# Projections of raw tokens by centred weights in plain f32, with the norm's scale at the eviction, instead of three-pass products of normalised tokens

### Which function is being tuned?

```python
def _apply_kernel(x, orf):
    m, d_k = orf.shape
    proj = jnp.einsum('bhld,md->bhlm', x, orf) / d_k ** 0.25
    norm = jnp.sum(x * x, axis=-1, keepdims=True) / (2.0 * math.sqrt(d_k))
    return (jnp.exp(proj - norm) + EPS) / math.sqrt(m)

# token weighting: h = tanh(x@W1+b1); softmax of h@W2+b2 over one step, times x; text: rows of a table
h = concatenate([tok(x), txt_w[x_txt]], axis=1)
# attention on _layernorm(h), then a residual
q = split(x @ Wq.T + bq)
k = split(x @ Wk.T + bk)
v = split(x @ Wv.T + bv)
q_phi = _apply_kernel(q, orf)
k_phi = _apply_kernel(k, orf)
kv = jnp.einsum('bhlm,bhld->bhmd', k_phi, v)
ksum = jnp.sum(k_phi, axis=2)
num = jnp.einsum('bhlm,bhmd->bhld', q_phi, kv)
den = jnp.einsum('bhlm,bhm->bhl', q_phi, ksum)
out = (num / den[..., None]) @ Wo.T + bo
# second norm, then a low-rank feed-forward: gelu((x@U1)@V1+b1)@U2@V2+b2, and a residual
```

### Which lines change?

The mean of each weight column is taken out of the weights by a product with a constant matrix (1/256) and a subtraction on DVE, since projecting a centred row equals projecting the row by centred weights. TensorE then multiplies the raw transposed columns of x, as loaded, by the centred weights in plain f32, for keys and values together (512 columns of output, rows as partitions). DVE applies the row's scale and adds the bias while it evicts. Keys and queries are transposed afterwards; ACT and DVE split them and ACT squares them, POOL takes the low part of all squares. Key sums come from four products with ones per tile in the bank of the value sums. Biases arrive as single rows and are spread by TensorE, the epsilon of the queries moves from DVE to POOL, the high part of V1 from POOL to ACT. The text tile has its own small projection, and the loads and the lists are reordered. The core of the diff (of the last list, only the new order is shown):

```diff
+PROJECTIONS = [("kv", 0), ("kv", 1), ("kv", 2), ("kv", 3), ("kv", 4), ("kv", 5), ("txt", 8), ("q", 0), ("q", 1), ("kv", 6), ("kv", 7)]
...
+TURNS = [0, 1, 2, "txt", "q", 3]
...
+SCORES = [("k", 0), ("k", 1), ("k", 2), ("k", 3), ("k", 4), ("k", 5), ("k", 8), ("q", 0), ("q", 1), ("q", 2), ("k", 6), ("k", 7), ("q", 3)]
...
+            sp.dma_start(kvw[:], kv_w).then_inc(kv_in, 16)
             load_cols(0)
             load_rows(0)
             load_cols(1)
             load_rows(1)
-            load_rows(OWN)
-            sp.dma_start(keyw[:], key_w).then_inc(key_in, 16)
+            sp.dma_start(orfw[:], orf_w).then_inc(orf_in, 16)
             load_cols(2)
-            sp.dma_start(valw[:], val_w).then_inc(val_in, 16)
+            sp.dma_start(qryw[:], qry_w).then_inc(qry_in, 16)
             load_cols(3)
-            sp.dma_start(orfw[:], orf_w).then_inc(orf_in, 16)
+            load_rows(2)
             load_rows(3)
+            sp.dma_start(tbias[:], txt_b).then_inc(txtb_in, 16)
             sp.dma_start(outw[:], out_w).then_inc(out_in, 16)
-            sp.dma_start(qryw[:], qry_w).then_inc(qry_in, 16)
             sp.dma_start(restw[:], rest_w).then_inc(rest_in, 16)
...
+            def squares_lo(e):
+                pool.wait_ge(sq_hi_ready, T_OF[e] + 1)
...
+                elif e == "q":
+                    ins = nc.gpsimd.tensor_tensor(qsq[:, 1, :, 0:CHUNK], sqq[:], qsq[:, 0, :, 0:CHUNK].bitcast(F32), ALU.subtract)
+                else:
+                    ins = nc.gpsimd.tensor_tensor(ksq[:, e % 2, 1], sqk[:, e % 2], ksq[:, e % 2, 0].bitcast(F32), ALU.subtract)
+                ins.then_inc(sq_lo_ready, 1)
...
+            def query_eps(s):
+                pool.wait_ge(phi_ready, TURN_OF["q", s] + 1)
+                nc.gpsimd.tensor_scalar(qphi[:, query_pairs(s), 0:N2], qphi[:, query_pairs(s), 0:N2], KERNEL_EPS, None, ALU.add).then_inc(qphi_ready, 1)
...
+            rstd(0, chunk_cols(0))
             pool.wait_ge(quad_hi, 1)
             nc.gpsimd.tensor_tensor(quad[:, 1], orf_scaled[:], quad[:, 0].bitcast(F32), ALU.subtract).then_inc(quad_ready, 1)
...
+            squares_lo(3)
+            query_eps(0)
+            query_eps(1)
+            query_eps(2)
+            pool.wait_ge(v1_hi, 1)
+            query_eps(3)
+            nc.gpsimd.tensor_tensor(v1[:, 1], v1_raw, v1[:, 0].bitcast(F32), ALU.subtract).then_inc(v1_ready, 1)
...
+            def evacuate(e):
+                act.wait_ge(turned, T_OF[e] + 1)
+                if e in (2, 3):
+                    act.wait_ge(sq_lo_ready, T_OF[e - 2] + 1)
+                    act.wait_ge(scores_done, TURN_OF["k", CHUNK_TILES[e - 2][-1]] + 1)
+                if e == "txt":
...
+                raw = sqq[:] if e == "q" else sqk[:, e % 2]
+                square = qsq[:, 0, :, 0:CHUNK] if e == "q" else ksq[:, e % 2, 0]
+                high = qs[:, 0, :, 0:CHUNK] if e == "q" else ks[:, e % 2, 0]
+                nc.scalar.activation(raw, turned_chunk(), ACT.Square).then_inc(sq_ready, 1)
+                act.wait_ge(sq_ready, T_OF[e] + 1)
+                nc.scalar.activation(square, raw, ACT.Copy).then_inc(sq_hi_ready, 1)
+                nc.scalar.activation(high, turned_chunk(), ACT.Copy).then_inc(hi_ready, 1)
...
+            def centre():
+                dve.wait_ge(kv_in, 16)
+                dve.wait_ge(mean_done, 1)
+                for k in range(KD):
+                    nc.vector.tensor_tensor(wkv[:, k, :], wkv_raw[:, k, :], ps[:, MEAN_BANK[0], 0:2 * D], ALU.subtract).then_inc(centred, 1)
...
-            def normalise(c):
-                if c >= 2:
-                    dve.wait_ge(xln_turned, c - 1)
-                for t, g in enumerate(CHUNK_TILES[c]):
-                    r = ROWS[g]
-                    ins = nc.vector.tensor_scalar(xln[0:r, c % 2, t, :], xh[0:r, g, :], mv[0:r, g, 0:1], sc[0:r, g:g + 1],
-                                                  ALU.subtract, ALU.mult)
-                ins.then_inc(xln_ready, 1)
...
+            def project(e):
+                kind, g = e
+                dve.wait_ge(proj_done, USE_OF[e] + 1)
+                bank = proj_bank(e)
+                if kind == "kv":
+                    if g == 0:
+                        dve.wait_ge(bias_ready, 1)
+                    ins = nc.vector.scalar_tensor_tensor(out=kvt[:, g, :], in0=ps[:, bank, 0:2 * D], scalar=sc[:, g:g + 1], in1=bkv,
+                                                         op0=ALU.mult, op1=ALU.add)
...
+                ins.then_inc(proj_ready, 1)
+            def turned_lo(e):
+                dve.wait_ge(hi_ready, T_OF[e] + 1)
...
+                    ins = nc.vector.tensor_tensor(ks[:, e % 2, 1], turned_chunk(), ks[:, e % 2, 0].bitcast(F32), ALU.subtract)
+                ins.then_inc(lo_ready, 1)
+            centre()
             image_statistics(0)
-            then(image_statistics(1))
             logits(0)
             weights(0)
-            scales(P, chunk_cols(0))
-            dve.wait_ge(x_in[OWN], 16)
-            row_statistics(IMG_CHUNK[OWN][:1])
+            scales(chunk_cols(0))
+            image_statistics(1)
+            scaled(0, chunk_cols(0))
+            project(("kv", 0))
+            project(("kv", 1))
             logits(1)
-            scaled(0, P, chunk_cols(0))
-            normalise(0)
             weights(1)
-            scales(P, chunk_cols(1))
...
-            dve.wait_ge(ksum_ready, POOL_SUMS)
-            for g in range(POOL_SUMS, G):
-                r = ROWS[g]
-                dve.wait_ge(phi_ready, TURN_OF["k", g] + 1)
-                nc.vector.tensor_tensor(ksum[0:r, :], ksum[0:r, :], kphi[0:r, slot(g)].rearrange("p k m -> p (k m)"), ALU.add).then_inc(ksum_late_ready, 1)
-                dve.wait_ge(ksum_late_ready, g - POOL_SUMS + 1)
-            query_eps(0)
...
             dve.wait_ge(rest_in, 16)
-            dve.wait_ge(ksum_done, 1)
-            nc.vector.scalar_tensor_tensor(out=kvm[:, KD:2 * KD, :], in0=halves(ps[:, KSUM_BANK, 0:KD * P]),
+            dve.wait_ge(kv_done, G)
+            nc.vector.scalar_tensor_tensor(out=kvm[:, KD:2 * KD, :], in0=halves(ps[:, SUM_BANK, KD * P:2 * KD * P]),
                                            scalar=KERNEL_EPS * L, in1=both(mask), op0=ALU.add, op1=ALU.mult).then_inc(kvm_ready, 1)
-            dve.wait_ge(kvm_ready, 1)
-            for hh in range(KD):
-                nc.vector.tensor_scalar(kvb[:, hh, :], kvm[:, KD + hh, :], bvc[:, hh:hh + 1], None, ALU.mult)
-            query_eps(1)
-            dve.wait_ge(kv_done, G)
-            then(nc.vector.tensor_tensor(kvn[:], halves(ps[:, KV_BANK, 0:KD * P]), both(mask), ALU.mult))
-            nc.vector.tensor_tensor(kvm[:, 0:KD, :], kvn[:], kvb[:], ALU.add).then_inc(kvm_ready, 1)
-            query_eps(2)
-            query_eps(3)
+            nc.vector.tensor_tensor(kvm[:, 0:KD, :], halves(ps[:, SUM_BANK, 0:KD * P]), both(mask), ALU.mult).then_inc(kvm_ready, 1)
...
+            def keep_busy(columns, bank=IDLE_BANK):
+                for _ in range(columns // P):
+                    nc.tensor.matmul(ps[:, bank, 0:P], ones[:], ones[:], start=True, stop=True)
+            def spread_bias(i):
+                n = min(2 * D, width(ROW_COLS) - 2 * D * i)
+                nc.tensor.matmul(ps[:, BIAS_BANK[i], 0:n], ones[0:1, :], brow[0:1, 2 * D * i:2 * D * i + n], start=True, stop=True).then_inc(bias_done, 1)
+            def mean_of(raw, dst):
+                for k in range(KD):
+                    ins = nc.tensor.matmul(dst, avg[:], raw[:, k, :], start=k == 0, stop=k == KD - 1)
+                ins.then_inc(mean_done, 1)
...
+            def bank_free(e):
+                if USE_OF[e] >= 2:
+                    pe.wait_ge(proj_ready, USE_OF[e] - 1)
+            def project_exact(g, k):
+                e = ("kv", g)
+                if k == 0:
+                    bank_free(e)
+                pe.wait_ge(centred, k + 1)
+                ins = nc.tensor.matmul(ps[:, proj_bank(e), 0:2 * D], halves(xT_chunk(CHUNK_OF[g]))[:, k, tile_cols(g)], wkv[:, k, :],
+                                       start=k == 0, stop=k == KD - 1)
+                if k == KD - 1:
+                    ins.then_inc(proj_done, 1)
+            def project(g):
+                for k in range(KD):
+                    project_exact(g, k)
...
+            def turn_free(e):
+                if T_OF[e] >= 1:
+                    pe.wait_ge(hi_ready, T_OF[e])
+                    pe.wait_ge(lo_ready, T_OF[e])
+            def turn(g):
+                c = CHUNK_OF[g]
+                if g == CHUNK_TILES[c][0]:
+                    turn_free(c)
                     pe.wait_ge(idn_in, 16)
-                elif c == 1:
...
-            def keys(c):
-                if c == 0:
-                    pe.wait_ge(wk_ready, 1)
-                    pe.wait_ge(half_ready, 1)
-                else:
-                    pe.wait_ge(xs_ready, c + 1)
+                pe.wait_ge(proj_ready, USE_OF["kv", g] + 1)
                 for hh in range(KD):
```

(210 more changed lines are left out.)

611 lines of the change are left out of this document (215 added, 396 removed).

### What does the profiler show before the change?

The page is one execution under the profiler, slowest core; times in us unless marked ns, Lnnn a source line. Parts: engine busy times, 40 slices in busy tenths (PEclk is TensorE's granted clock), DMA queues, the critical chain, the costliest instruction groups (busy, mean ns, idle before and its releaser), DMA issues.

```text
span 90.5 us, 1739 instructions; the slowest of 8 cores (87.1 to 90.5 us)
## 1 busy us (share of the span) xinstructions
PE 73.9 (82%) x680; PEld 57.0 (63%) x680; DVE 58.9 (65%) x132; ACT 41.4 (46%) x80; POOL 42.3 (47%) x43
## 2 busy tenths in 40 slices
PE   5757006997999989997899796999939899989970
PEld 5555005885999867886689584877714537864530
DVE  0042650357969997699999997999997867010061
ACT  0501040229469367954479165285423806265400
POOL 2018044033508610899999999899940024000000
PEclk9999955555599999999999999999999999999999
DMA  1998989993000000000000000000000000000003
GB/s 22 240 244 171 175 135 339 405 326 164 0 4 7 0 0 0 7 0 0 0 0 11 0 0 0 0 7 4 0 0 7 0 0 0 0 0 0 0 0 120
DMA packets 2696, 5.40 MB, mean 60 GB/s; under 512 B 360, under 2 KB 880, under 8 KB 2560
## 3 DMA queue, kind: packets, MB, share of 16 engines
q1 hardware_dynamic: 2320, 5.06, 20.1%
q10 hardware_dynamic: 336, 0.20, 1.1%
q0 software_dynamic: 32, 0.03, 0.1%
HBM read 5.02 MB, written 0.27 MB: 58 GB/s over the span
## 4 chain that ended last, share of the span: by engine, by line
DVE 41%; PE 29%; DMA 14%; SPq 4%; ACT 3%; issue 3%; POOL 2%; POOLq 1%; DVEq 0%
DMA xT<-in_xcol 14%; DVE hb L797 7%; DVE ksq L718 5%; DVE xln L696 5%; PE ps L1248 4%; DVE qphi L751 4%; DVE ksum L811 3%; DVE sc L689 3%; PE ps L964 3%; PE ps L936 2%; DVE xs L708 2%; PE ps L1175 2%; DVE ks L712 2%; PE ps L1242 2%; PE ps L1264 2%
## 5 line engine op out<-in xcount | busy, mean ns | idle before, releaser
L936 PE MATMUL ps<-xT,tokw 128*128 128x256 f32 x16 | 6.4, 536 | 7.3 <-DMA xT<-in_xcol 7.3
L529 ACT ACTIVATE kphi<-ps 128x1024 f32<-128x1024 f32 (+1 forms) x9 | 9.2, 1024 | 6.5 <-PE ps L1049 5.2
L417 POOL TENSOR_TENSOR rs<-vw,mhalf 128x2 f32<-128x2 f32 (+1 forms) x5 | 3.4, 671 | 17.5 <-DVE vw L684 17.5
L412 POOL TENSOR_TENSOR ksum<-ksum,kphi 128x1024 f32<-128x1024 f32 x4 | 10.2, 2550 | 0.0
L936 PEld LDWEIGHTS ps<-xT,tokw 128*128 128x128 f32 x16 | 3.7, 256 | 8.5 <-DMA xT<-in_xcol 6.2
L1039 PE MATMUL ps<-quad,ks 64*128 64x256 f32 (+1 forms) x108 | 8.5, 290 | 0.0
L388 POOL TENSOR_TENSOR vs<-vs 128x256 f32<-128x256 f32 (+1 forms) x8 | 7.6, 945 | 0.4
L1039 PEld LDWEIGHTS ps<-quad,ks 64*128 64x128 f32 (+1 forms) x108 | 6.8, 176 | 1.2 <-issue 0.6
L696 DVE TENSOR_SCALAR xln<-xh,mv,sc 128x256 f32<-128x256 f32 (+1 forms) x9 | 7.2, 846 | 0.1
L1109 PE MATMUL ps<-idle 128*128 128x128 f32 x34 | 6.4, 337 | 1.0 <-POOL idle L354 1.0
L1049 PE MATMUL ps<-quad,ksq 64*128 64x256 f32 (+1 forms) x72 | 5.9, 283 | 1.2 <-DVE ksq L718 1.2
(11 more groups left out here) (136 smaller groups left out, 188.6 us busy)
## 6 DMA issues: line engine op xcount, KB each, us to landing
restw<-in_rest_w SPq DMA_DIRECT2D x1, 1220.0 KB, 11.9
xT<-in_xcol SPq DMA_DIRECT2D x4, 256.0 KB, 8.0
xh<-in_xrow SPq DMA_DIRECT2D x4, 256.0 KB, 7.4
outw<-in_out_w SPq DMA_DIRECT2D x1, 384.0 KB, 11.1
keyw<-in_key_w SPq DMA_DIRECT2D x1, 259.0 KB, 7.7
valw<-in_val_w SPq DMA_DIRECT2D x1, 256.0 KB, 10.9
orfw<-in_orf_w SPq DMA_DIRECT2D x1, 256.0 KB, 11.8
qryw<-in_qry_w SPq DMA_DIRECT2D x1, 256.0 KB, 10.5
```

The lines of the kernel that those rows point to most:

```text
L412: nc.gpsimd.tensor_tensor(ksum[0:r, :], a, b, ALU.add).then_inc(ksum_ready, 2 if g == 1 else 1)
L529: nc.scalar.activation(by_half, ps[0:r, b:b + 2, :].rearrange("p u (k m) -> p u k m", k=KD), ACT.Exp).then_inc(phi_ready, 1)
L936: ins = nc.tensor.matmul(ps[:, H_BANK[c], 0:n], w1[:, k, :], x[:, k, :], start=k == 0, stop=k == KD - 1)
```

### How fast was the old version?

| | |
|---|---|
| time, median of 3 runs | 92.53 us (92.1 to 93.92) |
| profiled execution: time | 92.33 us |
| profiled execution: span of the slowest core | 90.5 us (cores: 87.1 to 90.5) |
| PE busy | 73.9 us, 82% |
| DVE busy | 58.9 us, 65% |
| ACT busy | 41.4 us, 46% |
| POOL busy | 42.3 us, 47% |
| chain that ended last | DVE 41%, PE 29%, DMA 14% |

### Did it help?

The edit cost 6.6% of the run time.

The kernel takes 98.62 us (98.44 to 99.02, 4 runs) against 92.83 us before (4 runs, one more than in the table above), so it is slower by 5.8 us, where 89.0 us was forecast. The ratio is 1.066, with a 95% interval of 1.057 to 1.074. The profiled execution took 98.65 us, with a span of 96.7 us on its slowest core (94.3 to 96.7).

The account below looks back on a forecast made before the run. The prediction took the vector engine to bound the kernel around the change. Its sum was 92.5 - 4.4 (earlier first scores) + 0.9 (key sums in series), about 89.0 us, with the main stretch unchanged; range 85.0 to 94.5 us.

Parts of the forecast that it names:

- That the vector engine sets the pace before and stops doing so: Between 30 and 66 us the vector engine is busy 33.3 of 36 us; 15 us less was estimated.
- Matrix work of 30 us becomes 35 us in the main stretch, which with 3.5 us of waits lasts 38.5 us, as before: From first scores to last sums, plain f32 products and key sums by ones replace about 9 us of three-pass products.
- The 38 us "to the last sums": Stretch before the change, from first scores at 28.6 us to about 67 us, with about 30 us of matrix work.
- waits for the transpose bank: Part of the case for a slower kernel: the single transpose bank adds waits, with no size of its own given.
- That first scores come 6 us earlier, booked as 4 us and put into the sum as 4.4: At the start, projections need only weights and raw columns, so first scores come at 22.5 us rather than 28.6.
- That part of the early half clock comes back: Clock at half from 11.3 to 24.9 us before; part probably returns, so 4 us of gain is booked, not 6.
- The way named for the other side: Clock halves during some 14 us of starting f32 work, first scores at 30 us, kernel 95.5 us; slower had chance 0.20.
- That the key sums in series with the value sums cost 0.9 us: At the end, key sums finish with the value sums, putting a product, transpose and copy in series: 0.9 us back.

### Why was the prediction wrong?

The forecast was 89.0 us, a gain of 3.5 us; the kernel took 98.62 us, a loss of 5.8.

**Main cause.** The largest single part of the loss is a late wait made by the scalar engine's list, with a stretch of half clock behind it. At 58 us the changed list puts the high part of V1 (moved there from GpSimd) and the evacuation of the last chunk of keys ahead of the exponentials that free the PSUM banks of the query scores. TensorE waited 2.2 us, and then seven of eight cores ran at half clock for about 3.4 or 6.8 us. With the list alone put in another order (one query exponential, the last chunk, then the other exponentials, and V1 at the end) the kernel took 94.75 us, 3.9 us of the 5.8 back, with the clock at full on all cores. That is still slower than before, at a ratio of 1.028, and above the range of the forecast, which ended at 94.5 us. What remains is matrix work that fills the room the vector engine left (in the main stretch, from the first scores to the end of the sums, TensorE is busy for 38.0 of 38.8 us, before for 35.2 of 38.4), a longer series behind the sums (1.2 us), and no earlier start to pay for them: after the change first scores came 1.2 us later at the median of the cores. The steps:

- *That the vector engine sets the pace before and stops doing so*: right as far as the chain goes, with less to gain than was thought. It went from 58.9 to 36.4 us busy, 22.5 us less where 15 were estimated, and from 41% of the chain to 9%. But TensorE had little room before: in the 38.4 us from the first scores until the value sums were taken up it was busy for 35.2. What the vector engine released was taken up by TensorE, which rose to 85.7 us in all.
- *Matrix work of 30 us becomes 35 us in the main stretch, which with 3.5 us of waits lasts 38.5 us, as before*: the step failed as the kernel stood, with 43.4 us on the slowest core. With the order of the scalar engine's list mended, the stretch took 38.8 us, but that the sum fits is in part luck: TensorE was busy for 38.0 us of it and idle for 0.8, so the work was put about 3 us too low and the waits as much too high (busy time counts some latency). The 38 us "to the last sums" also reach past them: the last product of the sums ended at 64.6 us, 36.0 us behind the first scores, and at 67.0 us the vector engine, busy with epsilons, took up the value sums. As the kernel stood, TensorE was idle for 2.4 us, no more than was booked for waits; what was not booked at all is the half clock behind one long wait, up to 3.0 us. The forecast looked at waits for the transpose bank and not at the order of the scalar engine's list. A part of the estimate was tested: leaving out the key sums of seven tiles, 3.0 us of products, made the stretch 2.6 us shorter and the kernel 3.0 us faster (95.64 us).
- *That first scores come 6 us earlier, booked as 4 us and put into the sum as 4.4*: this failed, and it is the second large miss. They came at a median of 28.9 us over the cores, against 27.7 before, and at 28.6 us on the slowest core of both. The forecast counted weights and x as what a projection needs, and left out what stands ahead of them in TensorE's own list: bias products 4.6 us, idle products 2.0 us, means of the weights 2.7 us, 9.4 us in all without a wait, while the weights had been there since 4.8 us. These products also ran at about half their later rate; at the later rate they would have taken about 4.7 us (an estimate from 0.43 us for each half of 512 columns, in proportion for the shorter bias product, and 0.11 us for half of an idle product). With the bias products left out, the first scores came at a median of 25.8 us, but at 27.3 us on the two slowest cores, which waited up to 2.0 us for loads and then ran at half clock for 3.4 or 6.8 us. That kernel took 97.42 and 97.64 us in the two executions that can be compared, 1.1 us less.
- *That part of the early half clock comes back*: wrong by the granted clock, which stayed at full from 11 to 25 us in the profiled execution, with TensorE busy 11.7 of 13.6 us there instead of 9.8. The first scores came no earlier for it. The way named for the other side, 95.5 us by half clock while some 14 us of f32 work run at the start, was not what happened either: the clock fell at 62 us.
- *That the key sums in series with the value sums cost 0.9 us*: right. From where the vector engine takes up the value sums to the end of the kernel it takes 24.7 us, 1.2 more than before.

On the slowest core this adds up: 0 at the start, 5.0 us in the main stretch, 1.2 behind it, the 6.2 us by which the span grew. Against the forecast of -4.4, 0 and 0.9 us, the misses are 4.4, 5.0 and 0.3 us.

For the price of plain f32, the Trainium skill, "FP8 and Floating Point Precision", section "TensorE Precision Notes", says that true FP32 is four passes through the array. The traces agree. At full clock one f32 matmul of 256 columns takes 0.43 us of the chain and one fp32r pass 0.11 us. Four passes in place of three add a quarter of the four, 3.4 us at 1.7 us for each of eight tiles; with a quarter of the projected columns left out, the main stretch got 1.6 us shorter and the first scores came 1.4 us earlier.

For the clock, the traces show a fall behind a wait of about 2 us at 60 us, on seven of eight cores, and none on any core once the wait there was 0.4 us. The Trainium skill, "TensorE: Matmul & The Clock Gate", section "HAM oscillation — how this bites in real kernels", says that idle gaps between groups of matmuls let the gate throttle again, and shows it for waits of about 3 to 5 us for a DMA. That agrees in kind, and here waits of 2.0 to 2.2 us already had a fall behind them. But with two exponentials moved ahead, three of eight cores had a wait of 2.0 us and kept full clock, so a wait of this length made a fall likely here and not certain.

### What carries over to other kernels?

When work moves from one engine to another, read the lists of both in order, also far from the change: a cast of 1.0 us and an evacuation of 1.6 us ahead of the query exponentials made 3.9 us of a loss of 5.8. Add up what stands in TensorE's list ahead of the first useful product before booking an earlier start, since freeing a dependency gives nothing while the list is still busy (here 9.4 us ahead of the first product with x). And a wait of 2 us on TensorE in a dense stretch should be booked with a possible stretch of half clock behind it, here 1.6 us for the wait and 1.5 to 3 us for the clock.

### What did the hardware show that was not expected?

- The first products of the kernel ran slowly although the row of the granted clock says full. A half of a bias product, 512 columns on one partition, took 0.85 us from start to start, and so did halves of the means until 11.2 us. The same halves in the projections took 0.43 us at 15 us. The one partition alone is not the reason: halves of idle products, 128 columns on 128 partitions, took 0.21 us each between them, and 0.11 us in the kernel before at 6.5 us on its slowest core. With the bias products out, the means ran fast on three cores (median record 0.59 us) and slower on the others (0.60 to 1.06). In the kernel before, too, cores differ: records of 256 columns took 0.21 us from start to start at 5.5 us on the slowest core and 0.43 us on core 4. What holds it back was not separated.
- The late half clock lasts about 3.4 or 6.8 us in all records here and is not the same on all cores of one execution: from first scores to the end of the sums, 40.4, 41.8 and 43.1 us stand side by side under one list. With bias products or projected columns taken out ahead of it, all eight cores had the longer one, and with the key sums of seven tiles taken out, five had the shorter and none the longer in the profiled execution. Why was not tested.
- GpSimd adds the epsilon to a 128x528 tile of query features in 1.53 us, DVE took 1.07 us for it.
